# Key operands' zeros by transfers in place of memsets, abel terms two pairs later, and two chunks' sums on GpSimd in place of VectorE

### Which function is being tuned?

```python
# x: (8, 512, 128) float32; 16 heads of 8; 8 experts, hidden 256, 2 experts for each token
def _forward(x, ...):                      # the feed-forward part
    residual = x
    xn = (x - mu) * jax.lax.rsqrt(var + EPS) * ln_gamma + ln_beta
    abel_out = _gelu(xn @ abel_w + abel_b)
    logits = xn @ moe_gate_w + moe_gate_b
    topw, topi = jax.lax.top_k(logits, K)
    ...
    h = _gelu(jnp.einsum('bsd,edh->ebsh', xn, ew1) + eb1[:, None, None, :])
    eo = jnp.einsum('ebsh,ehd->ebsd', h, ew2) + eb2[:, None, None, :]
    moe_out = jnp.einsum('ebsd,bse->bsd', eo, w_dense)
    for i in range(NROT):
        moe_out = moe_out @ expm(gens[i])
    gate = jax.nn.sigmoid(combined @ gc_w + gc_b)
    mixed = abel_out * (1.0 - gate) + moe_out * gate
    return residual + mixed

x = x + 0.5 * _L0_ffn_ref(_layernorm(x), ...)
x = x + _L0_attn_ref(_layernorm(x), ...)   # causal, with alibi bias
x = x + 0.5 * _L0_ffn_ref(_layernorm(x), ...)
```

### Which lines change?

The constants' DRAM tensor now has all 128 partitions of a key operand, zeros among them, so that a transfer (`key_rows`) writes zeros and constants together. Most of these transfers go out from SyncE's queue in the set-up, each as soon as the rows scattered out of that space are gone; the last two, for the place of the abel terms, go out from ScalarE's queue at pairs 36 and 38. The four memsets of GpSimd and eight smaller loads on ScalarE's queue are gone. The abel terms of the first layer start at pair 7 instead of 5. The sums and x additions of chunks 0 and 1 pass from VectorE to GpSimd, each behind its own gather, and later steps for chunk 1 move by some pairs.

```diff
@@ -50,9 +50,10 @@
 SPARE = 2 * CH * SEQ
 X_BUFS, Y_BUFS, W_BUFS, DEEP = 6, 5, 5, CH
 X_TOP = 4
-DVE_SUMS = [(0, 0), (0, 1)] + [(1, c) for c in range(CH)]
-POOL_SUMS = [(0, c) for c in range(2, CH)]
+DVE_SUMS = [(1, c) for c in range(CH)]
+POOL_SUMS = [(0, c) for c in range(CH)]
 EARLY_LOADS = 3
+KEY_PIECES = (NH // 2, NH // NG)
 
 
 def x_slots():
@@ -170,7 +171,8 @@
     z_rows = dram_rows("z_rows", [(REGION + P) * E] * len(RUN_CHUNKS))
     y_rows = dram_rows("y_rows", [NT * P * SWITCH[0], NT * P * (QUADS - SWITCH[0])] + [SPARE + 2 * E * P] * 2)
     abel_in, abel_act = (nc.dram_tensor(n, (CH * SEQ, D), FP32, kind="Internal").ap() for n in ("abel_in", "abel_act"))
-    bias_q_r, bias_k_r = (nc.dram_tensor(n, (P - ROW_MAX, a, SEQ), FP32R, kind="Internal").ap() for n, a in (("bias_q_r", NG), ("bias_k_r", NQ)))
+    bias_q_r, bias_k_r = (nc.dram_tensor(n, (p, a, SEQ), FP32R, kind="Internal").ap()
+                          for n, p, a in (("bias_q_r", P - ROW_MAX, NG), ("bias_k_r", P, NQ)))
     ctx = ExitStack()
     with ctx:
         def sb(name, shape, dt=FP32):
@@ -390,7 +392,6 @@
         norm_ok, norm_rows, norm_spread, norm_max = (sem(n) for n in ("norm_ok", "norm_rows", "norm_spread", "norm_max"))
         gate_bias_ok = sem("gate_bias_ok")
         bias_in = [sem(f"bias_in{u}") for u in range(2)]
-        keys_zeroed = [sem(f"keys_zeroed{u}") for u in range(2)]
         set_dve = Steps(sem("set_dve"), 10**6)
         scaled, genT_ok, pow2_ok, pow3_ok = sem("scaled"), sem("genT_ok"), sem("pow2_ok"), sem("pow3_ok")
         horner, squared = sem("horner"), sem("squared")
@@ -545,8 +546,7 @@
         def operands(engine, b, u, h):
 
             if early(b, 1):
-                engine.wait_ge(bias_in[u], 16 * (1 + NQ))
-                engine.wait_ge(keys_zeroed[u], 2)
+                engine.wait_ge(bias_in[u], 16 * (1 + KEY_PIECES[u]))
                 engine.wait_ge(att_cst, 1)
             else:
                 wait(engine, b_scores, b - 2, UNITS * HALF * (h + 1))
@@ -569,7 +569,13 @@
 
             wait(engine, abel_added, 0)
             engine.wait_ge(ab_stored, 16 * CH)
-            wait(engine, summed, DVE_SUMS.index((0, 1)))
+            x_done(engine, 0, 1)
+
+        def key_rows(engine, u, first, n):
+
+            q = first // NG
+            engine.dma_start(kZ[u][:, first:first + n, :].bitcast(FP32),
+                             bias_k_r[:, q:q + 1, :].bitcast(FP32).to_broadcast([P, n, SEQ])).then_inc(bias_in[u], 16)
 
         def up_to(engine, steps, layer, n):
             engine.wait_ge(steps.sem, steps.per * layer + n)
@@ -683,19 +689,37 @@
                 sp.dma_start(ab_all[c], abel_in[SEQ * c:SEQ * (c + 1), :].rearrange("(t p) d -> p t d", p=P)).then_inc(ab_loaded[half], 16)
 
             sp.wait_ge(cst, ZEROED + 1)
-            for g in range(3):
+            def key_rows_of(g):
+
+                z_sent_up_to(sp, g)
+                key_rows(sp, 0, 2 * g, 2)
+
+            keep_abel(0)
+            sp.wait_ge(bias_cast, 32)
+            key_rows(sp, 1, NG, NG)
+            for g in range(1, 3):
                 keep_abel(g)
             zero_gaps(0)
+            for g in range(2):
+                key_rows_of(g)
             for g in range(3, CH - 2):
                 keep_abel(g)
+                if g > 3:
+                    key_rows_of(g - 2)
             for q in range(X_TOP):
                 load_x(0, q)
+            key_rows_of(4)
             for g in range(CH - 2, CH):
                 keep_abel(g)
             sp.wait_ge(w2T_pe, 4)
             for q in range(X_TOP, X_BUFS):
                 load_x(0, q)
+            for g in range(5, CH - 1):
+                key_rows_of(g)
+            key_rows(sp, 0, 2 * (CH - 1), 2)
             zero_gaps(1)
+            z_sent_up_to(sp, CH - 1)
+            key_rows(sp, 1, 0, NG)
             for q in range(X_BUFS, QUADS):
                 store_y(q - X_BUFS)
                 load_x(0, q)
@@ -834,6 +858,7 @@
 
             def sum_pairs(layer, c):
                 n = POOL_SUMS.index((layer, c))
+                up_to(pool, abel_added, layer, 10 * (c + 1))
                 sums_in_up_to(pool, layer, c)
                 pairs, ab = terms(layer, c)
                 both = pairs[:, :, 0, :]
@@ -860,28 +885,18 @@
                 if 14 <= p < 18:
                     send_z(2 * CH - 1, ((p - 14) // 2,), range(2 * (p % 2), 2 * (p % 2) + 2))
 
-            def zero_keys(u, half):
-
-                g_.memset(kZ[u][0:ROW_MAX, NH // 2 * half:NH // 2 * (half + 1), :].bitcast(FP32), 0.0
-                          ).then_inc(keys_zeroed[u], 1)
-
             def first_experts():
 
-                for g in range(CH - 1):
-                    z_sent_up_to(pool, g)
-                zero_keys(0, 0)
-                zero_keys(0, 1)
-                z_sent_up_to(pool, CH - 1)
-                zero_keys(1, 0)
                 for b in range(2):
                     gather(b)
-                for b in range(2):
-                    attention_roots(b)
+                    if b:
+                        attention_roots(0)
+                    sum_pairs(0, b)
+                    finish_x(0, b)
+                attention_roots(1)
                 obias(0)
                 obias(1)
                 v_place(0, 0)
-                abel_terms_gone(pool)
-                zero_keys(1, 1)
                 gather(2)
                 sum_pairs(0, 2)
                 finish_x(0, 2)
@@ -961,7 +976,7 @@
 
             first_roots_(0)
             pool.dma_start(bias_q_r, bias_q_c[ROW_MAX:P, :, :]).then_inc(bias_cast, 16)
-            pool.dma_start(bias_k_r, bias_k_c[ROW_MAX:P, :, :]).then_inc(bias_cast, 16)
+            pool.dma_start(bias_k_r, bias_k_c).then_inc(bias_cast, 16)
             g_.memset(expert_bias[:, :, :], 0.0).then_inc(cst, 1)
             pool.wait_ge(cst, ZEROED)
             pool.dma_start(b2_in[0:E, :], eb2).then_inc(ld_pool, 16)
@@ -1123,26 +1138,21 @@
                 if n < 2:
                     act.dma_start(qT[n][ROW_MAX:P, :, :].bitcast(FP32), bias_q_r.bitcast(FP32)).then_inc(bias_in[n], 16)
                     return
-                u, q = divmod(n - 2, NQ)
-                if q == 0:
-                    for g in range(CH - 1) if u == 0 else range(CH - 1, CH):
-                        z_sent_up_to(act, g)
-                if (u, q) == (1, NQ // 2):
+                if n == 2:
                     abel_terms_gone(act)
-                act.dma_start(kZ[u][ROW_MAX:P, NG * q:NG * q + NG, :].bitcast(FP32),
-                              bias_k_r[:, q:q + 1, :].bitcast(FP32).to_broadcast([P - ROW_MAX, NG, SEQ])).then_inc(bias_in[u], 16)
+                key_rows(act, 1, NG * n, NG)
 
             def beside_experts(layer, p):
 
                 if layer == 0:
-                    for n, at in enumerate((4, 6, 10, 12, 14, 16, 18, 20, 36, 38)):
+                    for n, at in enumerate((4, 6, 36, 38)):
                         if p == at:
                             load_bias(n)
                     if p == 21:
                         gate_tanh(0)
-                    if p == 24:
+                    if p == 28:
                         gate_tanh(1)
-                    for b, at in ((0, 27), (1, 33)):
+                    for b, at in ((0, 27), (1, 34)):
                         if p == at:
                             x_high(b)
                         if p == at + 2:
@@ -1772,7 +1782,7 @@
                             copy_w1(n)
                     if p >= 2:
                         y_out_(p - 2)
-                    c, part = divmod(p - 5, 3)
+                    c, part = divmod(p - (7 if layer else 5), 3)
                     if 0 <= c < CH:
                         if part == 0:
                             abel_dots(c)
@@ -1920,25 +1930,19 @@
                         y_places(0)
                     if p == 6:
                         y_places(1)
-                    if p == 20:
-                        sum_pairs(0, 0)
                     if p == 22:
-                        finish_x(0, 0)
                         attention_stats(0)
-                    if p == 23:
-                        sum_pairs(0, 1)
-                    if p == 25:
-                        finish_x(0, 1)
-                        attention_stats(1)
                     if p == 26:
                         attention_norm(0)
                     if p == 28:
                         x_low(0)
-                    if p == 30:
+                    if p == 29:
+                        attention_stats(1)
+                    if p == 31:
                         attention_norm(1)
                     if p == 32:
                         q_k_low(0)
-                    if p == 34:
+                    if p == 35:
                         x_low(1)
                     if p == PAIRS:
                         q_k_low(1)
```

### Where does the old version spend its time?

How to read it: one execution, slowest core, us unless ns; L and a number is a source line. 1 busy time by engine, 2 the same in 40 slices (tenths; PEclk the granted TensorE clock), 3 DMA queues, 4 the chain that set the end, 5 groups by cost and what they waited for, 6 DMA issues and landing times.

```text
span 852.9 us, 18400 instructions
## 1 busy us (share of the span) xinstructions
PE 684.3 (80%) x5103; PEld 512.0 (60%) x5103; DVE 579.4 (68%) x2057; ACT 414.4 (49%) x931; POOL 489.4 (57%) x588
## 2 busy tenths in 40 slices
PE   1467875997979798999989999999997878889860
PEld 1457864886865564655656556565653447778750
DVE  3677877888839874866868767686774125687565
ACT  2245321554640464555655556556555555646440
POOL 2567784062305574677868777373645555567772
PEclk9768995998998999999999999999999889989985
DMA  8413532583245304023041230312201136333375
GB/s 216 160 49 99 130 97 54 149 180 92 68 125 166 78 11 106 6 67 91 7 119 34 62 95 6 89 27 52 68 11 52 56 88 161 86 81 92 103 217 168
DMA packets 86703, 77.15 MB, mean 90 GB/s; under 512 B 14497, under 2 KB 72492, under 8 KB 86444
## 3 DMA queue, kind: packets, MB, share of 16 engines
q1 hardware_dynamic: 71240, 51.21, 23.4%
q0 software_dynamic: 8800, 18.93, 7.5%
q10 hardware_dynamic: 6564, 5.83, 2.7%
HBM read 36.79 MB, written 30.34 MB: 79 GB/s over the span
## 4 chain that ended last, share of the span: by engine, by line
PE 47%; DVE 28%; issue 7%; ACT 4%; DMA 4%; SPq 4%; POOL 2%; ACTq 2%; DVEq 2%; POOLq 0%
PE bank L2366 8%; PE bank L2294 8%; PE bank L2341 7%; PE bank L2196 5%; PE bank L2210 3%; PE pair L2137 3%; DVE mx L1840 2%; DVE mx L1842 2%; SPq L565 2%; DVE arena L1714 2%; DVE arena L1761 2%; DVE stat L1343 1%; POOL y_rows L899 1%; DVE table L1666 1%; DVEq L1757 1%
## 5 line engine op out<-in xcount | busy, mean ns | idle before, releaser
L1260 ACT ACTIVATE arena<-bank 128x512 f32<-128x512 f32 x320 | 186.0, 600 | 172.5 <-PE bank L2341 170.6
L930 POOL TENSOR_SCALAR_AFFINE_SELECT arena<-arena 128x256 f32<-128x256 f32 (+1 forms) x192 | 94.4, 516 | 125.0 <-ACT arena L1260 124.8
L2294 PE MATMUL bank<-kZ,qT 128*128 128x512 f32 (+3 forms) x512 | 149.2, 359 | 17.9 <-DVE mx L1843 6.7
L2341 PE MATMUL bank<-qT,kZ 128*128 128x512 f32 (+3 forms) x512 | 155.4, 374 | 2.2 <-DMA qT<-mT_zero 1.5
L1195 ACT ACTIVATE arena<-bank,hidden_bias 128x128 f32<-128x128 f32 x320 | 91.6, 369 | 107.4 <-PE bank L2196 105.9
L2294 PEld LDWEIGHTS bank<-kZ,qT 128*128 128x128 f32 x512 | 87.9, 197 | 65.2 <-DVE mx L1843 19.6
L2196 PE MATMUL bank<-arena 128*128 128x128 f32 x640 | 97.0, 299 | 31.9 <-DVE arena L1761 22.7
L1840 DVE TENSOR_REDUCE mx<-bank 128x1 f32<-128x512 f32 x128 | 87.4, 682 | 48.0 <-PE bank L2268 47.4
L2196 PEld LDWEIGHTS bank<-arena 128*128 128x128 f32 x640 | 85.2, 207 | 40.7 <-issue 36.6
L2210 PE MATMUL bank<-w_rot,arena 128*128 x640 | 102.7, 299 | 5.7 <-ACT arena L1195 5.3
L2366 PE MATMUL bank<-arena,vA 128*9 128x512 f32 (+3 forms) x1024 | 94.0, 447 | 15.8 <-issue 6.4
(11 more groups left out here) (275 smaller groups left out, 1251.4 us busy)
## 6 DMA issues: line engine op xcount, KB each, us to landing
arena<-z_rows SPq DMA_DIRECT2D x160, 66.0 KB
qT<-parts SPq DMA_DIRECT2D x42, 128.0 KB
kZ<-parts SPq DMA_DIRECT2D x168, 32.0 KB
y_rows<-arena SPq DMA_DIRECT2D x20, 264.0 KB, 3.7
beside_kZ<-y_rows SPq DMA_DIRECT2D x7, 528.0 KB, 7.5
z_rows<-in_spare SPq DMA_DIRECT2D x4, 528.0 KB, 6.0
z_rows<-in_spare SPq DMA_DIRECT2D x32, 66.0 KB
w<-in_ew SPq DMA_DIRECT2D x2, 1024.0 KB, 6.1
```

The source lines that it names most:

```text
L930: g_.affine_select(out=cut, in_=cut, compare_op=ALU.is_ge, fill=0.0, base=0, pattern=[[0, 2], [0, blocks], [1, P]], channel_multiplier=-1) ...
L1260: a_(dst, src, ACT.Exp).then_inc(exp_ok.sem, 1)
L2294: mm(outp, qT[u][:, t, query_tile * P:(query_tile + 1) * P], kZ[u][:, h, 0:keys], start=start, stop=False, skip_group_check=(kind != "full"))
L2341: return mm(outp, kZ[u][:, h, lo:lo + P], qT[u][:, t, lo:SEQ], start=start, stop=True, skip_group_check=(kind != "full"))
```

### How long did it take before?

| | |
|---|---|
| Time, median of 3 runs | 850.66 us (850.29 to 852.13) |
| Profiled execution, its own time | 854.67 us |
| Its span | 852.9 us |
| TensorE matmul busy | 684.3 us (80%) |
| VectorE busy | 579.4 us (68%) |
| ScalarE busy | 414.4 us (49%) |
| GpSimd busy | 489.4 us (57%) |
| Mean granted TensorE clock | 0.92 |

### What did the forecast say?

In the first expert layer TensorE, VectorE and ScalarE move in step, so a long VectorE instruction stops all three. Sum: 850.7 - 13 + 2 = 839.7; predicted 839.5 us, 8 times in 10 between 832 and 848.

### Did it help?

The edit saved 2.1% of the run time.

The changed kernel takes 833.11 us (median of 10 runs, 829.31 to 836.02) beside 850.54 us (848.15 to 853.08) for the kernel before: ratio 0.979, 95% interval 0.9767 to 0.9813, about 17.4 us faster.

A forecast was written before the change was run, and what follows sets the result against it.

The forecast's parts named there:

- the memsets hold up VectorE and TensorE by 13 us: First expert layer: removing four GpSimd memsets, beside which VectorE stops and TensorE waits, saves about 10.8 + 2.2 = 13 us.
- 2 us given back by the transfers: Some 6 MB more transfers, mostly in set-up, 2 MB near pairs 36 and 38, cost 2 us.
- the sums on GpSimd are worth nothing: First expert layer, chunks 0 and 1: VectorE waits 2 to 4 us per chunk, eating what giving up the sums saves.

### Why the prediction came out on the right side, and where its sum was wrong

The prediction forecast 839.5 us from 850.7 (13 us gained by taking the memsets away, 2 us given back by transfers, nothing from the sums), with a range of 832 to 848; 833.1 was measured. The side was right; the sum was not. It lies as near to the result as it does by luck: gains that it left out (8.3 us in the second expert layer, 3 to 5 us by the sums) and a price of the transfers that it took too small have opposite signs.

**The main cause.** The largest single part of the 17.4 us is the one that the prediction left out. With only the abel terms of the second expert layer moved from pair 5 to pair 7, the kernel before became 8.3 us faster (ratio 0.9902, 0.9875 to 0.9929); with only that step taken back, the changed kernel was 8.2 us faster than before (0.9904, 0.9882 to 0.9927) instead of 17.9 by the ratio. ScalarE makes the Gelu of an abel term after the activations of pair p, and VectorE, which at that place of its program still handles the results of pair p - 2, came to the dot product first and waited 10.0 us in six pieces; behind it stood the w1 copies for the next pairs. Two pairs later the Gelu is done. The second expert layer takes 123.0 to 124.5 us in the four profiles with pair 5 and 114.2 to 115.8 us in the four with pair 7. Its matmuls themselves take some 4 us less, too: TensorE is busy there for 104.3 to 106.6 us at a mean granted clock of 0.92 to 0.94 with pair 5, and for 99.7 to 102.4 us at 0.95 to 0.98 with pair 7, with 836 matmul records in each. The prediction never priced this: it had taken `7 if layer else 5` for the first layer, where nothing changed.

**Step "the memsets hold up VectorE and TensorE by 13 us": about right in size, made up of other parts.** In two traces the stage that the hold falls in, from the experts' first matmul to the first transfer of key operands, takes 123.2 and 118.9 us with the memsets, and 107.7 and 107.5 us with transfers in their place and the sums still on VectorE: 11.2 to 15.6 us less. The range is wide because the two with memsets, one execution each, lie 4.3 us apart, though their programs are the same there. Three parts can be priced. First, writing the same zeros twice, 10.4 us more of memsets, made the kernel slower by 10.0 us between medians and 8.6 us by the ratio (1.0101, 1.0055 to 1.0146); one copy was held 20.30 us, TensorE waited 21.08. So the hold reaches the end almost in full, and which operation it meets is chance (the operation of 56 elements in one execution, a copy in another). Second, beside the fourth memset TensorE waits 0.97 us, not the 2.2 us that the prediction read from the length of the held copy. Third, and left out by the prediction, TensorE ran at a granted clock of 0.50 for some 4.5 to 8.5 us after the hold; by an estimate from these lengths, at half the pace, that is 2 to 4 us. Doubling the memsets doesn't price this third part, since the slow stretch comes once with six memsets as with three. Together 11.6 to 15.0 us.

That VectorE is held agrees with the Trainium skill, "SBUF — State Buffer", section "SBUF: two separate sides", which calls the pair of ports that VectorE and GpSimd share an exclusive lock: a GpSimd operation, or one of certain VectorE operations, takes it for its whole instruction if it comes first, and the other is blocked. By "whole instruction" alone a copy would be free after one memset of 3.5 us; the traces show it held through three (9.93 us) and six (20.30 us) in a row.

**Step "2 us given back by the transfers": too small, and this is the term that failed.** With the memsets replaced by transfers and nothing else changed, the kernel was only 5.0 us faster (0.9941, 0.9918 to 0.9964), although the hold of some 11 us was gone. Two places show the price. The last landing of the first key operands takes 5.72 to 6.03 us in the four kernels with these transfers at their places, against 3.17 to 3.40 us in the three with memsets; from the first operand transfer to the first scores it is 16.9 to 17.8 us against 14.1 to 14.3, some 3 us more. With the two transfers of 1 MB issued at pairs 32 and 33 instead of 36 and 38, ahead of the key operands' own, the landing fell to 2.46 us and the whole to 13.4 us, so it is those two that run beside the key operands' own. That agrees with the Trainium skill, "DMA: Bandwidth & Descriptors", section "Issuing engines are not separate DMA queues": transfers of different engines' queues run on the same 16 DMA engines and interleave. And the experts' first matmul comes at 119.3 to 123.3 us in the five kernels with transfers (mean 121.2) and at 117.9 to 119.3 us in the three with memsets (mean 118.6), some 2.6 us more, and 4.7 us more in the kernel with the transfers alone; that the x rows land later behind the zeros in the same queue fits (before its first matmul on x rows, a transpose, TensorE stands for 4.7 us in that kernel and 1.4 us in the kernel before), but was not tried. So the transfers give back some 5.6 us by the means and 7.7 us in the trace of the kernel with them alone, not 2. The 11.2 to 15.6 us gained in the stage less 7.7 make 3.5 to 7.9 us, beside the measured 5.0 (3.1 to 7.0).

**Step "the sums on GpSimd are worth nothing": too small a gain.** GpSimd's line is as long as forecast (43.1 us to x of chunk 1, 43 foretold), but VectorE waits only 1.7 us for it, not 2 to 4 us at each chunk. Taking the sums back to VectorE left 12.6 us of the 17.4; with and without them the kernels differ by 3.2 us in one pair and 5.3 us in the other. In the traces, from the experts' first matmul to the first operand transfer, it is (by the unrounded rows) 107.5 and 107.7 us in the two kernels with keys' transfers and sums on VectorE, and 105.1 to 106.6 us in the three with sums on GpSimd: 0.9 to 2.6 us. Where the rest of the 3 to 5 us lies is open.

So the parts, each by its own runs: abel terms 8.3, keys 5.0, sums 3.2 to 5.3, together 16.5 to 18.6, for 17.4 us between the medians and 17.9 by the ratio.

### What carries over to other kernels?

Read every conditional of a diff for the stage that it changes, then look in that stage for the wait that it can end; here one expression was worth half of the gain, and the wait of 10.0 us stood in the waits of before. A memset of GpSimd beside VectorE's copies in a tight loop is priced by the whole run of memsets, not by its own engine's idle time. Doubling it on the chip gives the price of the hold before anything is built, though not that of the slower TensorE clock after it, which came once for three memsets as for six. Zeros written by transfers are not free either: place them where no transfer on the critical path is due.

### What was not expected of the hardware?

A run of memsets on GpSimd, three or six back to back, holds one VectorE copy until the last ends (9.93 and 20.30 us for a copy of 0.29 us). The copy does not get in between them, not even where GpSimd's program has a semaphore wait between two memsets, as with the six (the waits are for memsets already done). Not every VectorE operation is held: beside the fourth memset a TENSOR_TENSOR took 0.68 us, as without a memset, and the copy right behind it was held until that memset's end.
